# An eighth table looked up by TensorE, a ring of 12 mark chunks, and indices in three runs with gaps

**Profiler page.** How to read it: one execution, slowest core, us unless ns; L and a number is a source line. 1 busy time by engine, 2 the same in 40 slices (tenths; PEclk the granted TensorE clock), 3 DMA queues, 4 the chain that set the end, 5 groups by cost and what they waited for, 6 DMA issues and landing times.

```text
span 442.4 us, 7960 instructions
## 1 busy us (share of the span) xinstructions
PE 354.0 (80%) x2800; PEld 331.8 (75%) x2800; DVE 218.8 (49%) x446; ACT 179.1 (40%) x280; POOL 308.5 (70%) x314
## 2 busy tenths in 40 slices
PE   0154279869899589959998789959997789978997
PEld 0154278769889588959988778959987788967976
DVE  3365286875255562475266553474356454373100
ACT  0221227512654163623653173613662173615833
POOL 5788737777777777777777777777777777777000
PEclk9995869988999899988999899988999899989999
DMA  3458312452125421362126321452126321441040
GB/s 122 109 173 214 142 52 65 112 136 64 55 61 137 114 61 53 91 164 59 53 65 149 94 59 53 104 150 59 53 59 152 91 63 51 114 131 56 12 106 9
DMA packets 48557, 40.57 MB, mean 92 GB/s; under 512 B 34220, under 2 KB 42300, under 8 KB 48540
## 3 DMA queue, kind: packets, MB, share of 16 engines
q0 software_dynamic: 9728, 19.94, 17.3%
q1 hardware_dynamic: 34652, 16.82, 14.0%
q10 hardware_dynamic: 4160, 3.58, 2.8%
HBM read 33.15 MB, written 7.17 MB: 91 GB/s over the span
## 4 chain that ended last, share of the span: by engine, by line
POOL 37%; PE 25%; DMA 16%; issue 14%; SPq 4%; ACT 2%; DVE 1%; POOLq 1%; ACTq 0%
POOL x L325 37%; PE ps_g L514 7%; DMA x<-tbl,index_now 6%; PE ps_g L532 5%; DMA small_sb<-small 4%; PE ps_h L567 4%; PE ps_t L501 3%; PE ps_h L603 2%; SPq L282 2%; DMA hot_scratch<-hot_index 2%; DMA wide<-hot_scratch 2%; ACT prod_store L666 1%; PE ps_h L611 1%; DMA scratch<-prod_store 1%; PE ps_g L603 1%
## 5 line engine op out<-in xcount | busy, mean ns | idle before, releaser
L325 POOL DMA_INDIRECT x<-tbl,index_now x304 | 307.5, 1012 | 101.1 <-issue 89.6
L437 DVE COPY x_t<-ps_t 128x512 f32<-128x512 f32 (+1 forms) x80 | 90.3, 1134 | 147.3 <-PE ps_t L501 144.7
L532 PE MATMUL ps_g<-marks,hot_hi 125*128 125x256 f32 x464 | 129.7, 313 | 18.0 <-DVE marks L394 10.5
L532 PE MATMUL ps_g<-marks,hot_lo 125*128 125x256 f32 x464 | 125.7, 305 | 0.0
L532 PEld LDWEIGHTS ps_g<-marks,hot_hi 125*128 125x128 f32 x464 | 100.7, 217 | 18.5 <-issue 18.5
L394 DVE TENSOR_SCALAR marks<-wide,row_number 125x512 fp32r<-125x512 f16 (+1 forms) x272 | 103.9, 452 | 17.9 <-DMA wide<-hot_scratch 17.9
L666 ACT COPY prod_store<-ps_g 108x432 f32<-108x432 f32 x128 | 102.4, 928 | 23.2 <-PE ps_g L514 23.2
L514 PE MATMUL ps_g<-x_t 128*108 128x108 f32 x1024 | 103.1, 259 | 2.2 <-ACT x_t L712 1.3
L501 PE MATMUL ps_t<-ident,x 128*128 128x128 f32 x304 | 51.9, 296 | 65.4 <-DMA x<-tbl,index_now 57.3
L514 PEld LDWEIGHTS ps_g<-x_t 128*108 128x108 f32 x1024 | 99.9, 175 | 4.2 <-ACT x_t L712 2.5
L532 PEld LDWEIGHTS ps_g<-marks,hot_lo 125*128 125x128 f32 x464 | 100.0, 215 | 0.0
(11 more groups left out here) (67 smaller groups left out, 149.1 us busy)
## 6 DMA issues: line engine op xcount, KB each, us to landing
scratch<-prod_store SPq DMA_DIRECT2D x32, 175.5 KB
x<-tbl,index_now POOLq DMA_INDIRECT x304, 2.5
prod_store<-tbl SPq DMA_DIRECT2D x6, 500.0 KB
wide<-hot_scratch ACTq DMA_DIRECT2D x24, 125.0 KB
mlp_store<-scratch SPq DMA_DIRECT2D x24, 117.0 KB
scratch<-prod_store SPq DMA_DIRECT2D x32, 42.2 KB
dense_new<-dense SPq DMA_DIRECT2D x8, 128.0 KB, 2.4
mlp_store<-w_pair SPq DMA_DIRECT2D x1, 702.0 KB
```

Of the source, the lines that this page charges most:

```text
L325: pool.indirect_dma_start(out=x[t][:, n, :], out_offset=None, in_=tables[n], in_offset=bass.IndirectOffsetOnAxis(ap=index_now[t][:, n:n + ...
L437: nc.vector.tensor_copy(x_t[t][:, :].rearrange("p (b n) -> p n b", n=N)[:, 1 + fs.start:1 + fs.stop, :], bank[:, 0:len(fs), :]).then_inc(x ...
L532: last = nc.tensor.matmul(bank[:, k * BATCH:(k + 1) * BATCH], part[:, at:at + D], marks[u][:, c, k * BATCH:(k + 1) * BATCH], start=(c == 0 ...
```

**Starting point.**

| what | value |
|---|---|
| time, median of 3 runs | 447.75 us (444.68 to 448.45) |
| span of the profiled execution | 442.4 us |
| TensorE (PE) busy | 354.0 us, 80% |
| GpSimd (POOL) busy | 308.5 us, 70% |
| VectorE (DVE) busy | 218.8 us, 49% |
| ScalarE (ACT) busy | 179.1 us, 40% |
| share of the chain that ended last | POOL 37%, PE 25%, DMA 16%, issue 14% |
| 304 gathers (L325, POOL) | 307.5 us, mean 1012 ns |
| 272 marks (L394, DVE) | 103.9 us, mean 452 ns |

**Reference program.**

```python
e = jnp.stack([tbl_0[ids[:, 0]], ..., tbl_25[ids[:, 25]]], axis=1)        # (2048, 26, 128)
combined = jnp.concatenate([dense[:, None, :], e], axis=1)                # (2048, 27, 128)
interactions = jnp.einsum('bnd,bmd->bnm', combined, combined)
z = jnp.concatenate([dense, interactions[:, TRIU_I, TRIU_J]], axis=1)     # 128 + 351 columns
h = jnp.concatenate([z, dense], axis=1)
h = jnp.maximum(h @ W_top1 + b_top1, 0.0)                                 # 512
h = jnp.maximum(h @ W_top2 + b_top2, 0.0)                                 # 256
y = h @ W_top3
```

**Patch.** An eighth table, of 1250 rows, joins unit 3, which then has two tables and 10 chunks; 18 tables are gathered, 36 indirect DMAs in a batch. The two buffers of marks become one ring of 12 chunks: chunk n is written once chunk n-12 has been read (counted round at the end of a batch's 34 chunks), the two tables of a unit are multiplied chunk by chunk in place of table by table, and the marks are made at other places of the order. A unit's 512 indices are stored in `wide` as three runs of 171 with 2 elements between them, and `make_marks` reads them as three runs. Early scratch data moves from `x_t` to `mlp_store`, so the weights' loads wait for the index arithmetic.

```diff
+    RING = 12
+    PER_BATCH = sum(UC)
...
-    MARKS_AFTER = [[[(1, 4, 8)], [], [], [(2, 0, 8)], [(3, 0, 10)]],
-                   [[], [(0, 0, 4)], [(0, 4, 8)], [], [(1, 0, 4)]]]
+    MARKS_AFTER = [[[(1, 4, 8)], [], [(2, 0, 4)], [(2, 4, 8)], [(3, 0, 4)]],
+                   [[(3, 4, 10)], [(0, 0, 4)], [(0, 4, 8)], [(1, 0, 4)], []]]
     BUFFERS = 2
-    assert PAIR_N <= HALF and CHUNKS == 5 and LOOKUPS == 4 and UC == [8, 8, 8, 10]
+    THIRDS = 3
+    THIRD = [-(-len(unit) * BATCH // THIRDS) for unit in UNITS]
+    PADDED = [THIRDS * third for third in THIRD]
+    assert PAIR_N <= HALF and CHUNKS == 5 and LOOKUPS == 4 and UC == [8, 8, 8, 10] and HOT == 8
     assert max(table.shape[0] for table in hot_tables) <= 2048
...
     def marked(i, u):
-        return i * sum(UC) + sum(UC[:u])
+        return i * PER_BATCH + sum(UC[:u])
+    def before_in_ring(at):
+        return (0, at - RING) if at >= RING else (1, at + (PER_BATCH - 1 - at) // RING * RING)
...
         IDS = SLOTS * BATCHES * GATHERED
-        early = x_t[1][:, :].bitcast(i32)
-        raw_ids = early[:, 0:IDS + 2 * GATHERED]
-        wrap = early[:, IDS + 2 * GATHERED:2 * (IDS + GATHERED)]
-        hot_raw_ids = early[0:BATCHES * HOT, 2 * (IDS + GATHERED):2 * (IDS + GATHERED) + BATCH + 2]
-        wrap_hot = early[0:BATCHES * HOT, 2 * (IDS + GATHERED) + BATCH + 2:2 * (IDS + GATHERED + BATCH) + 2]
         LATE = UNITS[-1][0]
         hot_raw = [prod_store[0:HR, COLS[h]:COLS[h + 1]] for h in range(LATE)]
-        behind = 2 * (IDS + GATHERED + BATCH) + 2 - COLS[LATE]
-        hot_raw += [x_t[1][0:HR, behind + COLS[h]:behind + COLS[h + 1]] for h in range(LATE, HOT)]
+        hot_raw += [x_t[1][0:HR, COLS[h] - COLS[LATE]:COLS[h + 1] - COLS[LATE]] for h in range(LATE, HOT)]
-        row_of = early[0:HR, behind + COLS[HOT]:behind + COLS[HOT] + sum(UC)]
         row_number = sb("row_number", [HR, sum(UC)])
-        wide = [sb(f"wide{b}", [HR, HP * BATCH], fp16) for b in range(BUFFERS)]
-        marks_store = [sb(f"marks{b}", [HR, UC[b] * HP * BATCH], fp32r) for b in range(BUFFERS)]
-        marks = [marks_store[u % BUFFERS][:, 0:UC[u] * len(UNITS[u]) * BATCH].rearrange("p (c x) -> p c x", c=UC[u])
-                 for u in range(LOOKUPS)]
+        wide = [sb(f"wide{b}", [HR, THIRDS, max(THIRD) + 2], fp16) for b in range(BUFFERS)]
+        marks = sb("marks", [HR, RING, max(PADDED)], fp32r)
         dense_new = sb("dense_new", [D, BATCH])
         mlp_store = sb("mlp_store", [P, KP * BATCH + (C1 + C2) * BATCH + BATCH])
+        early = mlp_store[:, :].bitcast(i32)
+        raw_ids = early[:, 0:IDS + 2 * GATHERED]
+        wrap = early[:, IDS + 2 * GATHERED:2 * (IDS + GATHERED)]
+        behind = 2 * (IDS + GATHERED)
+        hot_raw_ids = early[0:BATCHES * HOT, behind:behind + BATCH + 2]
+        wrap_hot = early[0:BATCHES * HOT, behind + BATCH + 2:behind + 2 * BATCH + 2]
+        row_of = early[0:HR, behind + 2 * BATCH + 2:behind + 2 * BATCH + 2 + PER_BATCH]
         pairs = mlp_store[0:PAIR_K, 0:KP * BATCH].rearrange("p (k b) -> p k b", k=KP)
...
         scratch = nc.dram_tensor("scratch", (N + 1, NW, LANES, RUN), fp32, kind="Internal").ap()
-        hot_scratch = nc.dram_tensor("hot_scratch", (BATCHES * HOT, BATCH), fp16, kind="Internal").ap()
+        TAIL = 64
+        hot_scratch = nc.dram_tensor("hot_scratch", (1, BATCHES * HOT * BATCH + TAIL), fp16, kind="Internal").ap()
...
                     sp.wait_ge(hot_index_ready, 1)
-                    sp.dma_start(hot_scratch[:, :], hot_index[:, :]).then_inc(hot_index_out, 16)
+                    sp.dma_start(hot_scratch[:, 0:BATCHES * HOT * BATCH].rearrange("o (r b) -> (o r) b", b=BATCH),
+                                 hot_index[:, :]).then_inc(hot_index_out, 16)
+                    sp.dma_start(hot_scratch[:, BATCHES * HOT * BATCH:], hot_index[0:1, 0:TAIL]
+                                 ).then_inc(hot_index_out, 16)
                     for b in range(BUFFERS):
                         sp.wait_ge(wide_in[b], 16)
+            sp.wait_ge(index_step, 6)
+            sp.wait_ge(hot_step, 3)
             sp.dma_start(w_dense2, w_dense.rearrange("(a p) h -> p a h", a=2)).then_inc(weights_in, 16)
...
-            def make_marks(i, u, c0, c1, free=True):
+            def make_marks(i, u, c0, c1, first=False):
                     dve.wait_ge(wide_in[u % BUFFERS], (i * (LOOKUPS // BUFFERS) + u // BUFFERS + 1) * 16)
-                    if free and u % BUFFERS == 1:
-                        dve.wait_ge(marks_read, marked(i - (u < BUFFERS), (u - BUFFERS) % LOOKUPS + 1))
                 for c in range(c0, c1):
-                    if free and u % BUFFERS == 0:
-                        dve.wait_ge(marks_read, marked(i - (u < BUFFERS), (u - BUFFERS) % LOOKUPS) + c + 1)
                     at = marked(0, u) + c
-                    nc.vector.tensor_scalar(marks[u][:, c, :], wide[u % BUFFERS][:, 0:len(UNITS[u]) * BATCH],
+                    back, of = before_in_ring(at)
+                    if not (first and back):
+                        dve.wait_ge(marks_read, marked(i - back, 0) + of + 1)
+                    nc.vector.tensor_scalar(marks[:, at % RING, 0:PADDED[u]], wide[u % BUFFERS][:, :, 0:THIRD[u]],
                                             row_number[:, at:at + 1], None, ALU.is_equal).then_inc(marks_ready, 1)
...
                         if first and t == 0 and q == 1:
-                            make_marks(0, 1, 0, UC[1], free=False)
+                            make_marks(0, 1, 0, 4, first=True)
                         if first and t == 0 and q == 2:
                             split_tables(1)
+                            make_marks(0, 1, 4, 8, first=True)
                         if first and t == 0 and q == 3:
...
                             elif not (first and u == 1):
-                                make_marks(i, u, c0, c1)
+                                make_marks(i, u, c0, c1, first)
                         if t == 0 and q == TAKE_DENSE_AFTER:
...
-            make_marks(0, 0, 0, UC[0], free=False)
+            make_marks(0, 0, 0, UC[0], first=True)
             split_tables(0)
...
                     pe.wait_ge(hot_lo_ready, SPLIT_BY[u])
-                for k, h in enumerate(UNITS[u]):
-                    for c in range(UC[u]):
+                for c in range(UC[u]):
+                    pe.wait_ge(marks_ready, marked(i, u) + c + 1)
+                    for k, h in enumerate(UNITS[u]):
                         at = COLS[h] + c * D
-                        if k == 0:
-                            pe.wait_ge(marks_ready, marked(i, u) + c + 1)
                         for part in (hot_hi, hot_lo):
                             last = nc.tensor.matmul(bank[:, k * BATCH:(k + 1) * BATCH], part[:, at:at + D],
-                                                    marks[u][:, c, k * BATCH:(k + 1) * BATCH],
-                                                    start=(c == 0 and part is hot_hi),
-                                                    stop=(c == UC[u] - 1 and part is hot_lo))
-                        if h == UNITS[u][-1]:
-                            last.then_inc(marks_read, 1)
+                                                    marks[:, (marked(0, u) + c) % RING, k * BATCH:(k + 1) * BATCH],
+                                                    start=(c == 0 and k == 0 and part is hot_hi),
+                                                    stop=(c == UC[u] - 1 and part is hot_lo), skip_group_check=True)
+                    last.then_inc(marks_read, 1)
...
                     act.wait_ge(marks_ready, marked(i - (u < BUFFERS), (u - BUFFERS) % LOOKUPS + 1))
-                hs, cols = UNITS[u], len(UNITS[u]) * BATCH
-                indices = hot_scratch.rearrange("(i h) b -> i (h b)", h=HOT)[
-                    bass.ds(i, 1), hs[0] * BATCH:hs[0] * BATCH + cols].broadcast_to([HR, cols])
-                act.dma_start(wide[u % BUFFERS][:, 0:cols], indices).then_inc(wide_in[u % BUFFERS], 16)
+                at = i * (HOT * BATCH) + UNITS[u][0] * BATCH
+                indices = hot_scratch[:, bass.ds(at, PADDED[u])].broadcast_to([HR, PADDED[u]])
+                act.dma_start(wide[u % BUFFERS][:, :, 0:THIRD[u]],
+                              indices.rearrange("p (k x) -> p k x", k=THIRDS)).then_inc(wide_in[u % BUFFERS], 16)
...
-            act.wait_ge(hot_index_out, 16)
+            act.wait_ge(hot_index_out, 32)
             load_indices(0, 0)
...
     sizes = [inputs[f"tbl_{f}"].shape[0] for f in range(TABLES)]
-    hot = sorted(range(TABLES), key=lambda f: sizes[f])[:7]
+    hot = sorted(range(TABLES), key=lambda f: sizes[f])[:8]
     gathered = [f for f in range(TABLES) if f not in hot]
```

**Forecast.** The prediction took GpSimd's gathers to set the pace, TensorE close behind. Seven batches give back about 9 us and one more table's load costs 3 to 4: net 6 us less, 441.5 us, range 428 to 459.

**Effect.** Change in run time: +0.3%.

The kernel after takes 446.32 us (median of 20 runs, 445.42 to 447.57), beside 444.78 us for the kernel before in the same 20 rounds: ratio 1.003, 95% interval 1.0016 to 1.0044. That is a small loss, well within 1%. Two large changes lie under it and cancel.

What follows compares the result with a forecast made beforehand.

Steps and rivals of the forecast that it cites:

- GpSimd set the pace, and two gathers fewer relieve it: Steady batch: 38 gathers take 47.5 of 49.26 us, TensorE close behind; 36 gathers at 1.25 us would take 45.0.
- The runs with gaps take the marks out of the fast form: VectorE's marks: probably 0.6 to 0.7 us each instead of 0.41, adding 7 to 10 us a batch, ending most gather stretching.
- VectorE would hold TensorE up for 3 to 5 us: Steady batch: 22 marks and five copies in a row, about 20 us, make TensorE wait; batch 47.5 to 48.5 us.
- TensorE's own work: Steady batch: TensorE's work without the wait for a gather, put near 44 to 45 us after the change.
- One more table of 0.64 MB ahead of the weights: Start: loading the extra table before the weights costs 3 to 4 us at 181 GB/s.
- VectorE's long series: Steady batch: 22 marks and five copies in a row on VectorE, about 20 us, to the end of lookup 3.
- The strongest way to the other side: Marks of 0.7 us make VectorE the pace, 50.4 us a batch; kernel 459 us. Slower by over 1%: chance 0.31.

**Why the prediction came out wrong.**

It forecast 441.5 us, 6 us less than before, with a range of 428 to 459. The kernel took 446.32 us, 1.5 us or 0.3% more than the 444.78 us of the kernel before in the same rounds: in the range, but on the other side. The forecast started from 447.75 us, the median of three runs, which is 3 us above the median of 20, and that hid part of the miss: the forecast time is off by 4.8 us, but the change itself, 6 us less against 1.5 us more, by 7.5.

The main cause of the measured outcome: the steady state gained more than was forecast, 13.8 us over the run where 9 were expected, and the start, up to the result of the first batch, lost 15.5 us (it came at 143.5 us and not at 128.0) where 3 to 4 were expected. Eleven of the 15.5 are lost by the time the indices of the third unit of looked-up tables (unit 2) have landed in SBUF. The weights land at 63.5 us and not at 53.9, 9.6 us later; ScalarE waits for them before it loads these indices, which takes 1.5 us longer too, so the indices land at 68.0 and not at 56.9, and VectorE, which works in a fixed order, stands for them with everything else behind. Issuing that one index load earlier, with all the same bytes loaded, brought the kernel from 446.3 to 438.0 us, from 0.3% over the kernel before to 1.5% under it.

- **GpSimd set the pace, and two gathers fewer relieve it: right, together with the gaps.** TensorE's waits for gathers, 22.1 us between 150 and 350 us, were gone. With all of the change but the eighth table, 18.7 us of them stayed; with all but the gaps, 12.8.
- **The runs with gaps take the marks out of the fast form, at 0.6 to 0.7 us, and end most of the stretching: right.** A mark took 0.67 us, and 0.41 before. With the change but only seven tables looked up, a gather's mean fell from 1012 to 965 ns and a batch from 49.2 to 47.4 us; with the change but one run of indices it rose to 1044 ns. The eighth table then took another 0.5 us off a batch (46.9).
- **VectorE would hold TensorE up for 3 to 5 us, and a batch take 47.5 to 48.5 us: too dark.** The batch took 46.9. Marks and copies are 11.9% and 6.8% of its chain of waits, but most were made while TensorE had other work: its waits for VectorE between 150 and 350 us add up to 5.7 us, 1.3 a batch, and it was busy for 44.8 of the 46.9 us. With fast marks, the eighth table kept, a batch was no shorter (47.5 us). So TensorE's own work set the pace, which the prediction had rightly put at 44 to 45 us. The steady gain was 13.8 us where 9 were forecast.
- **One more table of 0.64 MB ahead of the weights costs 3 to 4 us, at 181 GB/s: the step that failed.** It is a term of the sum that was mis-sized, and it stood for the whole start, which cost 15.5 us. With seven tables and all else as in the change the weights landed at 56.0 us, with eight at 63.5: the table alone cost 7.5 us there, which is 85 GB/s for its bytes, and 8.9 us at the first batch's result. The rate that the prediction took was that of all queues together, gathers among them; the queue that loads the tables and weights moved 4.6 MB from 19.6 to 53.9 us in the kernel before, about 134 GB/s.
- **What the term left out.** The other 6.6 us of the start's loss stayed with seven tables, and the sum had nothing for them. The gaps lengthen the first index loads from 4.26 to 6.66 us, and SyncE issues the remaining tables only behind them, so that even with seven tables the weights were 2 us later. The load of unit 2's indices itself took 4.49 us and not 2.96. And behind the landing VectorE had 30 slow marks and the copies between them to do in a row, up to 96 us; from the landing to the first batch's result it was 75.5 us and not 71.1. The prediction had reckoned VectorE's long series for the steady batches and not for the first one.
- **The strongest way to the other side, marks of 0.7 us that make VectorE the pace at 50.4 us a batch, did not come.** The marks were nearly that slow, but the batch was not; the time was lost in the start. That the time fell inside the range is no merit of the sum: two terms were off in opposite directions, the steady state by 5 us and the start by 12.

What stays open: why 0.64 MB cost 7.5 us when the queue's mean rate gives 5 (0.85 of them are a later start of the queue's remaining loads). The 4.4 us behind the landing are mostly the new order of VectorE's work: with the old order in the first batch alone they shrank by 3.5 (kernel 443.0 us). With fast marks in the new order they did not shrink (75.7 us from the landing), but there GpSimd's gathers had become the limit, so what the slow marks cost in the start is not shown. That GpSimd stood idle for 27.7 us looks like the cause, and alone it was not: with its next indices handed over early it went on 24.5 us sooner, stood again for the indices after those, and the kernel took 447.0 us, 0.45% over the kernel before.

The same small moves were also tried in the kernel before. The index load earlier gave 442.7 us (0.4% less), the hand-over of GpSimd's indices earlier 438.8 us (1.4% less). So part of what the moves give has nothing to do with the change; the change with its index load moved (438.0 us) is no faster, beyond the noise, than the kernel before with its hand-over moved. Both moves in one kernel were not run.

**What to carry to other kernels.**

A change of the loop is also a change of the start. Count what it loads ahead of the first loop, at the rate of the queue that carries it, and follow who waits for the end of that queue; here one small load behind a wait that it did not need handed 10 us of later weights on to the whole kernel. A long idle time is no proof of a cause: move what ends it and look whether a milestone further on moves as well, and whether the idle time only comes back later. If two parts of a change are bought together, time each alone; here the gaps, the ring and the new order with seven tables gained 0.7%, and the eighth table gave it back. And try a repair on the kernel before as well: part of its gain may be had without the change.

**What the runs showed of the hardware.**

- An index load of 0.13 MB on ScalarE's queue, in one piece a partition, took 3.0 us when it was issued behind the last weight (kernel before). In three pieces a partition it took 4.5 us there, and 23 us (35.5 to 58.7) when issued while SyncE's queue still had tables and weights to load. Issuing early is not landing early.
- The same bytes in three pieces a partition took longer: 4.49 us against 2.96 for one load, 6.66 against 4.26 for two. The packets of the queue that carries these loads rose from 4160 to 12160 over the kernel. With one piece again, all else as in the change, they were 4160, and the loads took 3.34 us (one) and 3.97 us (two).
- TensorE's clock was granted in full between 150 and 350 us in the kernel after (1.00), and 0.95 on average before. Two windows of the kernel before show where it fell, behind TensorE's wait for a gather (start:end, length, busy us (count) of PE, PEld, DVE, ACT, POOL, granted clock, DMA share, GB/s), and two rows of its chain of waits what 32 matmuls of a lookup took there and elsewhere:

```profile
291.00:295.60 4.60, 0.00 (x0) 0.00 (x0) 3.85 (x12) 0.58 (x2) 3.38 (x5) 0.88 0.57 143
295.60:299.00 3.40, 3.37 (x16) 3.38 (x17) 1.17 (x1) 0.00 (x0) 2.65 (x3) 0.50 0.30 94
```

```profile
135.52 3.76 PE ps_g L532 x32
...
296.74 5.86 PE ps_g L532 x32
```

After 4.6 us without a matmul the granted clock was 0.50 for the next 3.4 us, which is 1.2 GHz, and the 32 matmuls took 5.86 us; at 135.5 us, with the clock at 1.00, they took 3.76. With the waits for gathers gone, TensorE got this time back as well.
